# Expert steps strictly in turn, rows turned and fetched at other places, and first half's slots in another bank

**Profiler page.** One profiled execution on the slowest core, in us unless ns is written; L12 is line 12 of the kernel. 1 busy time (PEld: TensorE's weight loads), 2 busy tenths in 40 slices (PEclk: granted clock), 3 DMA queues, 4 the chain that ended last, 5 costly groups with the idle time before them and its releaser, 6 DMA issues.

```text
span 1167.7 us, 23927 instructions
## 1 busy us (share of the span) xinstructions
PE 1099.0 (94%) x9200; PEld 952.7 (82%) x9200; DVE 531.3 (45%) x1045; ACT 712.3 (61%) x1306; POOL 657.9 (56%) x666
## 2 busy tenths in 40 slices
PE   8999999998887768998899999999999999999996
PEld 7777777776665557898899999999999999999996
DVE  5556656587734633454433343333333333333332
ACT  4566665665423645686666666666666666666663
POOL 3134444432345734676856765677567756776644
PEclk9999999999988979999999999999999999999999
DMA  3122222211343313444534444444444443444333
GB/s 90 35 75 80 78 88 73 77 55 49 92 124 108 109 46 87 91 86 100 108 77 100 92 100 96 87 90 104 91 90 92 98 97 85 91 101 95 79 35 37
DMA packets 110320, 98.92 MB, mean 85 GB/s; under 512 B 12800, under 2 KB 104064, under 8 KB 110208
## 3 DMA queue, kind: packets, MB, share of 16 engines
q1 hardware_dynamic: 85632, 63.82, 18.5%
q0 software_dynamic: 24576, 33.57, 17.3%
HBM read 71.92 MB, written 25.43 MB: 83 GB/s over the span
## 4 chain that ended last, share of the span: by engine, by line
PE 55%; issue 3%; POOL 1%; DVE 1%; ACT 1%; DMA 0%; POOLq 0%; ACTq 0%
PE ex_hidden_ps L1729 25%; PE out_ps L1737 15%; PE first_bank L1737 13%; PE ex_xT_ps L1715 2%; DVE h_lo L1693 1%; POOL out_x L1607 1%; POOL x_rows L1596 0%; DMA x_rows<-x_scratch,slot_row 0%; POOL w_lo L1588 0%; ACT h_hi L1657 0%; POOLq L1528 0%; ACT o_rows L1640 0%; ACT w_hi L1629 0%; ACT hidden L1652 0%; ACT hidden L1649 0%
## 5 line engine op out<-in xcount | busy, mean ns | idle before, releaser
L1693 DVE TENSOR_TENSOR h_lo<-hidden,h_hi 128x512 fp32r<-128x512 f32 x248 | 202.1, 816 | 438.3 <-ACT h_hi L1657 438.2
L1649 ACT ACTIVATE hidden<-ex_hidden_ps,consts 128x512 f32<-128x512 f32 x224 | 153.9, 687 | 186.6 <-PE ex_hidden_ps L1729 184.6
L1588 POOL TENSOR_TENSOR w_lo<-w_in,w_hi 128x512 fp32r<-128x512 f32 x120 | 171.4, 1445 | 160.2 <-ACT w_hi L1629 159.8
L1607 POOL DMA_INDIRECT out_x<-o_rows,slot_row x128 | 205.2, 1603 | 52.2 <-issue 33.5
L1729 PE MATMUL ex_hidden_ps<-ex_x_hi,w_hi 128*128 128x512 f32 x448 | 182.3, 407 | 0.3 <-PEq L152 0.3
L1729 PE MATMUL ex_hidden_ps<-ex_x_lo,w_hi 128*128 128x512 f32 x448 | 178.4, 398 | 0.0
L1729 PE MATMUL ex_hidden_ps<-ex_x_hi,w_lo 128*128 128x512 f32 x448 | 176.3, 394 | 0.0
L1657 ACT ACTIVATE h_hi<-hidden 128x512 fp32r<-128x512 f32 x248 | 157.0, 633 | 22.8 <-ACT hidden L1652 0.4
L1737 PE MATMUL out_ps<-w_hi,h_hi 128*128 128x256 f32 x512 | 145.5, 284 | 3.8 <-DVE h_lo L1693 3.8
L1737 PE MATMUL out_ps<-w_hi,h_lo 128*128 128x256 f32 x512 | 145.5, 284 | 0.0
L1737 PE MATMUL out_ps<-w_lo,h_hi 128*128 128x256 f32 x512 | 145.4, 284 | 0.0
(11 more groups left out here) (208 smaller groups left out, 2284.6 us busy)
## 6 DMA issues: line engine op xcount, KB each, us to landing
w_in<-in_w SPq DMA_DIRECT2D x272, 128.0 KB, 2.3
recip_rows<-slot_index_scratch SPq DMA_DIRECT2D x64, 128.0 KB, 2.7
x_in<-in_x SPq DMA_DIRECT2D x16, 256.0 KB, 2.7
x_scratch<-x SPq DMA_DIRECT2D x32, 128.0 KB, 1.7
out_x<-x_out SPq DMA_DIRECT2D x16, 256.0 KB, 2.2
x_rows<-x_scratch,slot_row POOLq DMA_INDIRECT x128, 2.8
recip_rows<-in_w SPq DMA_DIRECT2D x16, 128.0 KB, 2.3
b<-in_b SPq DMA_DIRECT2D x16, 128.0 KB, 3.4
```

The lines of the kernel that those rows point to most:

```text
L1588: pool.tensor_tensor(w_lo[e % 2][:, m, :], w_in[m % W_RING][:, :], w_hi[e % 2][:, m, :].bitcast(F32), ALU.subtract).then_inc(w_done, 1)
L1607: pool.indirect_dma_start(out=dram["out"], out_offset=bass.IndirectOffsetOnAxis(ap=slot_row[:, e, TS * h + t:TS * h + t + 1], axis=0), in_ ...
L1649: act.activation(hidden[q % 2][:, :], hidden_ps[f % 2][:, :], ACT.Gelu_apprx_tanh, bias=consts[:, e, m:m + 1]).then_inc(gelu_done, 1)
L1693: dve.tensor_tensor(h_lo[q % 4][:, :], hidden[q % 2][:, :], h_hi[q % 4][:, :].bitcast(F32), ALU.subtract).then_inc(h_done, 1)
```

**Old kernel.**

- median of 3 runs: 1168.27 us (1168.15 to 1168.92)
- the profiled execution: 1169.49 us, span 1167.7 us
- TensorE matmul busy: 1099.0 us (94%)
- TensorE weight load busy: 952.7 us (82%)
- ScalarE busy: 712.3 us (61%)
- GpSimd busy: 657.9 us (56%)
- VectorE busy: 531.3 us (45%)
- DMA: 98.92 MB, mean 85 GB/s

**Reference program.**

```python
x = x + tanh(g_xattn) * attention(ctx, ctx, layernorm(x))     # feature maps, softmax, @ fc_w.T + fc_b
y = layernorm(x)
t = einsum('bnd,ed->ben', y, gate_query) / exp(log_temp)
for _ in range(6):                                            # Sinkhorn
    t = t - logsumexp(t, axis=-2); t = t - logsumexp(t, axis=-1)
gates, idx = top_k(exp(t), CAP)
expert_in = take_along_axis(y, idx)
h = gelu(einsum('becd,edf->becf', expert_in, w1) + b1)        # 1024 wide
expert_out = einsum('becf,efd->becd', h, w2) + b2
x = x + tanh(g_ffn) * scatter_add(idx, gates * expert_out)
```

**Modification.** Seven edits. (1) In the mixed part, half 1 and half 0 take strict turns, where before the order swapped at each half of an expert. (2) An expert's rows are turned one raw step earlier (steps 3 and 5 of eight instead of 4 and 6), and expert 1's rows are fetched ahead of batch 15's projections. (3) The first half's slots are transposed into bank A after the attention loop instead of into the sum bank within its last quarter; TensorE then waits for their reading ahead of batch 14's second projection. (4) Batch 15's projections come ahead of the first raw step. (5) Some matmuls of the identity ("warm") are added between the steps of the window. (6) The rows of the second expert visit are fetched at the end of the routing stage (`fetch_late(1)`) instead of at the start of the expert stage. (7) The bias is added two steps behind the last one of a half for experts 0 to 3, instead of three. One reading of logits moves ahead within its quarter on VectorE.

```diff
@@ -64,20 +64,21 @@
 
 def window_steps():
 
-    yield from (("fc", 1, 13), ("values", 1, 15), ("sums", 0, 15), ("fc", 0, 14), ("x2T", 0, 13), ("x2", 1, 13),
-                ("logits", 0, 13), ("fc", 1, 14), ("x2T", 1, 13), ("x2", 0, 14), ("logits", 1, 13), ("x2T", 0, 14),
-                ("turn", 0, 0), ("x2", 1, 14), ("logits", 0, 14), ("x2T", 1, 14), ("turn", 0, 1), ("normed", 0, 15),
-                ("logits", 1, 14), ("raw", 0, 0), ("fc", 0, 15), ("fc", 1, 15), ("x2", 0, 15), ("raw", 0, 1),
-                ("x2T", 0, 15), ("x2", 1, 15), ("fetch", 1, 0), ("raw", 0, 2), ("logits", 0, 15), ("x2T", 1, 15),
-                ("w1", 1, 0), ("raw", 0, 3), ("logits", 1, 15), ("w1", 1, 1))
+    yield from (("fc", 1, 13), ("values", 1, 15), ("sums", 0, 15), ("fc", 0, 14), ("x2T", 0, 13), ("warm", 4, 0),
+                ("x2", 1, 13), ("logits", 0, 13), ("fc", 1, 14), ("x2T", 1, 13), ("warm", 4, 0), ("x2", 0, 14),
+                ("logits", 1, 13), ("warm", 2, 0), ("x2T", 0, 14), ("turn", 0, 0), ("x2", 1, 14), ("logits", 0, 14),
+                ("warm", 9, 0), ("x2T", 1, 14), ("normed", 0, 15), ("turn", 0, 1), ("logits", 1, 14), ("fetch", 1, 0),
+                ("fc", 0, 15), ("fc", 1, 15), ("raw", 0, 0), ("w1", 1, 0), ("x2", 0, 15), ("raw", 0, 1), ("x2T", 0, 15),
+                ("w1", 1, 1), ("x2", 1, 15), ("raw", 0, 2), ("logits", 0, 15), ("x2T", 1, 15), ("raw", 0, 3),
+                ("logits", 1, 15), ("turn", 1, 0))
     at = 4
 
     def raw_step(at):
         if M <= at + 6 < M * RAW:
             yield "w1", (at + 6) // M, (at + 6) % M
-        if at % M in (4, 6) and at // M + 1 < RAW:
-            yield "turn", at // M + 1, at % M // 5
-            if at % M == 6 and at // M + 2 < RAW:
+        if at % M in (3, 5) and at // M + 1 < RAW:
+            yield "turn", at // M + 1, at % M // 4
+            if at % M == 5 and at // M + 2 < RAW:
                 yield "fetch", at // M + 2, 0
         yield "raw", at // M, at % M
 
@@ -305,7 +306,7 @@
         hidden = [fc_w[:, 2 * r:2 * r + 2, :].rearrange("p g d -> p (g d)") for r in range(2)]
         out_ps = max_ps
 
-        slot_ps = sum_ps[:, P:P + 2 * P]
+        slot_ps = (bank_a[:, 0:2 * P], sum_ps[:, P:P + 2 * P])
 
         def per_half(name):
             return [sem(f"{name}{h}") for h in range(2)]
@@ -534,16 +535,17 @@
                 pool.wait_ge(h_hi_done, m + 1)
                 pool.tensor_tensor(h_lo[m % 4], hidden[m % 2], h_hi[m % 4].bitcast(F32), ALU.subtract).then_inc(h_done_pool, 1)
 
-            def fetch_late():
+            def fetch_late(n):
+                e, h = VISITS[n]
                 pool.wait_ge(rows_turned, KD * RAW)
                 pool.wait_ge(slots_kept[1], 1)
                 for t in range(T):
                     pool.wait_ge(x2_stored[t], 16 * B)
                 for t in range(T * 2):
                     pool.indirect_dma_start(
-                        out=x_rows[0][t][:, :], out_offset=None, in_=keep["x2_rows"],
-                        in_offset=bass.IndirectOffsetOnAxis(ap=slot_row[:, 0, 4 + t:4 + t + 1], axis=0)
-                    ).then_inc(keep["rows_in"][0], 16)
+                        out=x_rows[n][t][:, :], out_offset=None, in_=keep["x2_rows"],
+                        in_offset=bass.IndirectOffsetOnAxis(ap=slot_row[:, e, 4 * h + t:4 * h + t + 1], axis=0)
+                    ).then_inc(keep["rows_in"][n], 16)
 
             def fetch_rows(e):
                 if e == 0:
@@ -603,7 +605,8 @@
                 elif step == "activate" and b < 4:
                     split_hidden(b)
                 elif step == "slots":
-                    fetch_late()
+                    fetch_late(0)
+                    fetch_late(1)
 
         @block.scalar
         def _(act):
@@ -878,7 +881,7 @@
             def turn_slots(h):
                 pe.wait_ge(listed[h], 2)
                 for k, twice in enumerate((at_twice, top_twice)):
-                    ins = pe.transpose(slot_ps[:, k * P:k * P + P], twice[h][:, :, :].rearrange("p a c -> p (a c)"),
+                    ins = pe.transpose(slot_ps[h][:, k * P:k * P + P], twice[h][:, :, :].rearrange("p a c -> p (a c)"),
                                        ident[:, :])
                 ins.then_inc(slots_turned[h], 1)
 
@@ -913,9 +916,6 @@
             def scores(i, c):
                 bm, bs, q = i + 1, (i if c > 0 else i - 1), (c - 1) % 4
                 n, phase = sinkhorn(i, c)
-                if i == B - 1 and c == 3:
-                    pe.wait_ge(recip_done, i)
-                    turn_slots(0)
                 if there(bm):
                     if c == 0:
                         pe.wait_ge(a_emptied, A_USE["z", 3, bm] + 1)
@@ -935,8 +935,6 @@
                             less_max(bs, q, g // 2)
                 if phase == 1:
                     turn_to_n(0, n)
-                if i == B - 1 and c == 3:
-                    pe.wait_ge(slots_kept[0], 1)
 
             def back_to_e(i, c):
                 n, phase = sinkhorn(i, c)
@@ -1011,6 +1009,8 @@
             def project(b, t):
                 bank, filled, emptied, use = rows_bank("fc", b, t)
                 pe.wait_ge(emptied, use)
+                if b == B - 2 and t == 1:
+                    pe.wait_ge(slots_kept[0], 1)
                 pe.wait_ge(normed, 2 * b + 2)
                 pe.wait_ge(weights_in, 2 * 16)
                 for g in range(G):
@@ -1111,6 +1111,8 @@
                         if there(i - 3):
                             route(i - 3, 1)
 
+            pe.wait_ge(a_emptied, A_USE["maxT", 1, B - 1] + 1)
+            turn_slots(0)
             scores(B, 0)
             for step, part, b in window_steps():
                 if step == "fc":
@@ -1130,6 +1132,9 @@
                     pe.wait_ge(recip_done, B)
                     pe.wait_ge(slots_kept[0], 1)
                     turn_slots(1)
+                elif step == "warm":
+                    for _ in range(part):
+                        pe.matmul(score_ps[1][:, 0:P], ident[:, :], ident[:, :], start=True, stop=True)
                 elif step == "out":
                     first_out(b)
                 elif step == "to_n":
@@ -1334,7 +1339,7 @@
 
                     half = slice(CAP * u, CAP * u + CAP)
                     for k in range(2):
-                        src = slot_ps[half, k * P:k * P + P].rearrange("p (t q e) -> p q e t", q=2, e=E)[:, u, :, :]
+                        src = slot_ps[h][half, k * P:k * P + P].rearrange("p (t q e) -> p q e t", q=2, e=E)[:, u, :, :]
                         if k == 0:
                             dve.tensor_copy(slot_row[half, :, 4 * h:4 * h + 4], src)
                         else:
@@ -1372,8 +1377,6 @@
             for i in ITERATIONS:
                 for c in QUARTERS:
                     n, phase = sinkhorn(i, c)
-                    if i == B - 1 and c == 3:
-                        keep_slots(0)
                     if c == 1 and there(i + 2):
                         split_inputs(i + 2)
                     if c == 2 and there(i - 1):
@@ -1393,6 +1396,8 @@
                         take_logits(i - 3, 0)
                     if c == 3 and there(i - 2):
                         norm_x2(i - 2, 0)
+                    if c == 3 and there(i - 3):
+                        take_logits(i - 3, 1)
                     if phase == 0:
                         route_out(0, n)
                     if c == 1:
@@ -1402,8 +1407,6 @@
                             stats(i + 3)
                     if c == 2 and there(i - 2):
                         add_attention(i - 2, 0)
-                    if c == 3 and there(i - 3):
-                        take_logits(i - 3, 1)
                     if phase == 1:
                         route_norm(0, n)
                     for r in top_rounds(i, c):
@@ -1413,6 +1416,7 @@
                     if i == B - 1 and c == 2:
                         list_slots(0)
 
+            keep_slots(0)
             for step, part, b in window_steps():
                 if step == "fc":
                     add_attention(b, part)
@@ -1471,7 +1475,7 @@
     early, late, every = range(M // 2), range(M // 2, M), range(M)
     order = b(0, early)
     for e in range(1, RAW):
-        order += in_turn(b(e - 1, late), a(e, early)) + in_turn(a(e, late), b(e, early))
+        order += in_turn(b(e - 1, late), a(e, early)) + in_turn(b(e, early), a(e, late))
     order += b(RAW - 1, late)
     for e in range(RAW, E):
         order += a(e, every) + b(e, every)
@@ -1486,6 +1490,7 @@
 VISITS = [(e, h) for e in range(E) for h in range(2) if h == 1 or e >= RAW]
 VISIT_NO = {visit: n for n, visit in enumerate(VISITS)}
 LAST = {AT[e, h, M - 1]: (e, h) for e in range(E) for h in range(2)}
+BIASED = {q + (2 if e < RAW else 3): (e, h) for q, (e, h) in LAST.items()}
 
 
 def split_positions():
@@ -1610,7 +1615,6 @@
                         in_=o_rows[h][t][:, :], in_offset=None, compute_op=ALU.add
                     ).then_inc(scattered[h][t], 16)
 
-            fetch_rows(1)
```

(4 more changed lines are left out.)

**Estimate beforehand.** TensorE was taken to bound the kernel (94% busy), idling mostly between 315 and 580 us. Terms 5.8 + 8 + 13 + 5.6 + 8 = 40 us from 1168 gave 1128; forecast 1129 us, range 1119 to 1142.

**After the run.** Faster: a run takes 2.3% less time than it did.

| | before | after |
|---|---|---|
| median of the runs | 1168.6 us (4 runs) | 1142.18 us (4 runs, 1140.25 to 1144.63) |
| ratio | | 0.9766, 95% interval 0.9735 to 0.9797 |
| span of the profiled execution | 1167.7 us | 1142.8 us |
| granted clock, mean | 0.978 | 0.995 |

The kernel became faster by 26 us. The forecast was 1129 us, 40 us faster, with a range up to 1142. The direction and the largest term held; about a third of the sum did not come.

What follows compares the result with a forecast made beforehand.

Steps and rivals of the forecast that it cites:

- the largest term: Sorting rounds: a row split turned ahead of VectorE's top rounds removes a 10.9 us wait; with the slow restart, 13 us gained.
- attention's end, window and Sinkhorn: First half's slots behind the attention loop, about 5.8 us; window's earlier row fetch and slow stretches covered by warm matmuls, 8 us.
- Expert entry: Start of the expert stage: the 4.1 us wait for rows goes, plus 1.5 us of slow clock, 5.6 us.
- Mixed steps: Expert stage's mixed steps: strict turn shortens three waits for h_lo, counted in part: 4 us of waits, 4 us of clock.

**Why the prediction was right in its direction and too large in its size.**

The kernel went from 1168.6 to 1142.2 us. The forecast was 1129 us in a range of 1119 to 1142, so 40 us of gain were forecast, 26 came, and the time ended at the upper edge of the range. The forecast put nearly all of TensorE's idle time between 315 and 580 us; in the trace before, 47 of 69 us lay there.

**The main cause, as forecast.** The largest term was the second row split of the last stashed expert. Before, it stood on VectorE behind the 11 us of top rounds, TensorE waited 10.9 us for it, and the work behind it restarted at the lower clock level (1.2 GHz: 0.50 at 415 to 420 us, 0.59 in the next 5 us). The forecast was 13 us for turning these rows ahead of the top rounds. From Sinkhorn's end to the slots the kernel took 26.4 us before and 14.0 after: 12.4 us. With only these rows turned one raw step later again, the wait was 11.1 us and the kernel took 1152.5 us, 10.3 us more.

**The step that failed most: attention's end, window and Sinkhorn.** The sum had 5.8 us for the slots that are transposed behind the attention loop and 8 us for rows fetched earlier and slow stretches covered by the warm matmuls, 13.8 us together. From the first half's affinities to the end of Sinkhorn the gain was 2.9 us. The waits that were counted went (3.3 us for the slots; of 3.8 us for rows 0.5 is left), and from 330 to 430 us no stretch is below 1.00 any more. But removing TensorE's wait does not shorten a chain that runs on other engines:
- TensorE came 8.3 us earlier to batch 14's first projection (322.7 against 331.0 us) and its input was not ready: the reciprocals of the softmax took 8.3 us through DRAM and back, and GpSimd's multiplication 2.5 us. It waited 2.9 us, and the granted clock was 0.66 from 325 to 330 us, where before the change it had been 0.50 from 320 to 325 us. With the first half's slots put back into the attention's last quarter, this wait was gone and the old one there again, and the stretch up to the last logits took no longer in the trace (61.5 us; 60.1 to 61.9 in the traces without that edit). The median of that run was 4.6 us higher, with overlapping intervals, so how much of the 5.8 us survives is not settled.
- The new list of steps put a weight split ahead of batch 15's normalisation on GpSimd. The inverse deviation stood behind it and started 3.7 us after its input was ready, because the weight's high part stood behind a stash on ScalarE. The forecast took the rearranged list as a gain and did not follow GpSimd's order. With the two splits moved behind the normalisations, the stretch from the first half's affinities to the last logits took 56.8 us instead of 60.4; the kernel's median fell by 2.2 us, within the scatter.
- In Sinkhorn TensorE's wait of 3.2 us for rows and the slow stretch behind it (0.50 at 360 to 365 us) went, but its waits for VectorE's steps of Sinkhorn rose from 9.6 to 12.0 us. VectorE now also has the last expert's row split to do ahead of Sinkhorn's end: with these rows turned late, the stretch from the last logits to Sinkhorn's end took 45.6 us, and with the early turning 47.5 us. The forecast counted the early turning as a gain alone; in these traces it takes some 2 us of its 12 back.

**An effect that was missed on the good side.** 2.8 us came before the changed window: VectorE reads one batch's logits earlier in its quarter, and TensorE's waits for that bank went from 3.0 to 0.3 us. That this is the cause is read from the two traces, not tested alone.

**Expert entry: the wait went, and a smaller one came.** 5.6 us were forecast for having the second visit's rows fetched already. The 4.1 us wait and the slow stretch behind it are gone. But GpSimd, free earlier, then did three weight splits in a row (435 to 438 us), and a new wait of 2.0 us for h_lo appeared there.

**Mixed steps: right cause, wrong remedy.** The forecast named the cause of the three old waits, GpSimd catching up on weight splits, and noted that the change leaves that order alone. It still counted 4 us of waits and 4 us of clock for the strict turn. Waits for h_lo and o_sum in the entry and the mixed steps were 10.4 us before and 11.1 after: each became shorter (3.8 us at most before, 2.0 for h_lo after), but there are six instead of three. What was saved is clock: one slow stretch is left of the three there. Entry and mixed steps together gave 7.5 us of the forecast 13.6. With the old order and the bias's old place put back, the median was 1148.6 us, but in its trace the stretch from the first product of the expert stage to the uniform steps took 144.5 us. That is 8.3 us less than before the change (152.8 us) without any strict turn, and the kernel with it took 145.3 us. By the traces the gain here comes with the earlier fetch, the other edit to these steps; by the medians the strict turn is worth 6 us. Its worth stays open between nothing and that.

The cause of these waits itself is shown. Holding GpSimd back so that its weight splits of the mixed steps no longer run three in a row (singly or in pairs up to 555 us), with nothing else changed, took these waits from 11.1 to 1.2 us, that stretch from 145.3 to 133.8 us, and the kernel to 1133.3 us. In the trace of the changed kernel VectorE's subtraction h_lo, which reads two operands from SBUF, takes 0.69 us by itself and 3.7 to 4.8 us beside three such splits in a row, and ends some 0.55 us behind the last of them. The Trainium skill, page "SBUF — State Buffer", section "Who interferes with whom", states that a VectorE instruction with two SBUF inputs contends with a GpSimd instruction that reads SBUF, and that the pair of ports which the two share is an exclusive lock. The traces agree that h_lo is held up, and show that it stays so to the end of the run of splits (3.8 to 4.4 us), not for one of them.

**What to carry to other kernels.**

Count a removed wait only as far as the next input that is not yet there: follow the chain on the other engines up to the point where TensorE would meet it, and read every engine's own order in the rearranged list, since one waiting instruction holds all behind it. A short, cheap piece of work behind a long sequence on its engine (a split behind the top rounds) is worth moving first, less what it then delays on that engine. Where GpSimd and a VectorE instruction with two operands both read SBUF, spread GpSimd's work instead of letting it catch up in a row, and only where there is slack to spread it into: the pace that gained 8.8 us in the mixed steps alone gained nothing when the uniform steps were paced as well.

**What the runs showed of the hardware that was not expected.**

VectorE's h_lo did not get its turn between GpSimd splits that followed each other: beside three splits of 3.71 us in all, one h_lo of otherwise 0.69 us lasted 4.68 us. Waits of TensorE of 1.4 to 2.0 us in the mixed steps of the kernel after left the granted clock at 1.00, while behind waits of 2.8 to 4.1 us in the expert stages of the two kernels the 5 us stretches showed 0.67 to 0.77, and 0.50 behind the 3.3 us wait for the slots. And executions of one and the same kernel were further apart than the effects of some single edits: 1144.1 to 1151.1 us with the old order of the mixed steps put back, 1142.3 to 1149.0 with the first half's slots put back into the attention's last quarter, so that the trace of one execution and the median of four can tell different things.
